# Attention block of a perceiver kernel: turns and attended values interleaved with other products

### What is the reference?

```python
x = x + _L0_xattn_ref(_layernorm(x), ctx_1024, Wq, Wk, Wv, Wo, gq, gk)   # 16 heads of 128, 1601 keys
x = x + _L0_attn_ref(_layernorm(x), w_attn, b_attn, w_proj, b_proj)
x = x + _L0_ffn_ref(_layernorm(x), w_gate_up, w_proj)

# _L0_attn_ref: 16 heads of 32, 64 tokens for each of 8 batches
q, k, v = split(x @ w_attn + b_attn, 3)
att = einsum('bhqd,bhkd->bhqk', q, k) * hd ** (-0.5)
att = softmax(where(causal, att, -inf))
out = einsum('bhqk,bhkd->bhqd', att, v)
return out @ w_proj + b_proj

# _L0_ffn_ref, with ternary weights
gate, up = split(x @ wq_gu.T, 2)
return rms_norm(silu(gate) * up) @ wq_p.T
```

### What was edited?

TensorE: the last output products of the first block (tile 3) go between the turns `y_turn(0)` and `y_turn(1)` and behind them. `attend` is split into the turn of a group (`p_turn`) and the attended values of a group (`attend`), and between them stand parts of `values(3)` and of the output products of the tiles before. The output product alternates between banks 1 and 7 instead of 7 alone. VectorE: the subtraction of the maximum is done for all four tiles before the split of the last weights, and the statistics are separated from the additions. Exponentials keep their whole-tile form and change place. Weights block 2 (the first of the down product) is widened before the third block starts by ScalarE (slot 2), GpSimd (slots 1 and 3) and VectorE (slot 0, at the start of that block); `late_block` leaves it out of the loop. `sc` moves to another place in SBUF, clear of the widened blocks.

```diff
+        def late_block(f):
+
+            j, fc = f // 4, f % 4
+            if fc == 0:
+                return 3 * j + 2 if f > 0 else None
+            return 3 * (j + 1) + fc - 1 if fc < 3 and j + 1 < NJ else None
...
-        A_BANKS = (6, 0)
+        A_BANKS, OUT_BANKS = (6, 0), (1, 7)
...
-            for m, heads in ((0, (13, 14)), (1, (13, 14)), (0, (15,)), (1, (15,)), (2, (13, 14, 15)), (3, (13, 14, 15))):
-                value_output(m, heads)
+            for m in range(2):
+                value_output(m, (13, 14))
+                value_output(m, (15,))
+            value_output(2, (13, 14, 15))
...
+                if parts[-1] == KD - 1:
+                    done.then_inc(v_mm, 1)
...
-            def attend(m):
...
-            def output(m):
+            def p_turn(m, g):
+                if g == 0:
+                    pe.wait_ge(diag_top, m + 1)
+                    pe.wait_ge(diag_low, m + 1)
+                if m == 0 and g < 2:
+                    pe.wait_ge(qk_biased, 2 * NQK)
+                else:
+                    pe.wait_ge(pT_copied, 4 * m + g - 1)
+                for h in range(4):
+                    t = pe.transpose(bank(4 + g % 2)[:, h * P:(h + 1) * P], p_diag[:, m % 2, 4 * g + h, :], ident[:])
+                t.then_inc(pT_turned, 1)
+
+            def attend(m, g):
+                pe.wait_ge(pT_copied, 4 * m + g + 1)
+                if g == 0:
+                    pe.wait_ge(v_biased, max(m + 1, MT - 1))
+                    if m == 1:
+                        pe.wait_ge(causal_scaled, 4 * MT)
+                    elif m > 1:
+                        pe.wait_ge(aT_lo_done, m - 1)
+                for h in range(4):
+                    head = 4 * g + h
+                    done = pe.matmul(
+                        bank(A_BANKS[m % 2])[h * SD:(h + 1) * SD, g * P:(g + 1) * P],
+                        v_nat[:, m, head * SD:(head + 1) * SD], pT[:, g, h * P:(h + 1) * P],
+                        start=True, stop=True)
+                done.then_inc(attend_mm, 1)
+
+            def output(m, parts):
                 cols = slice(m * P, (m + 1) * P)
-                pe.wait_ge(aT_lo_done, m + 1)
-                if m == 0:
-                    pe.wait_ge(wa_lo_done, 4 * KD)
-                    pe.wait_ge(v_biased, MT)
-                else:
-                    pe.wait_ge(x2_done, m)
-                for k in range(KD):
-                    done = products(pe, bank(7), aT_hi[:, k, cols], aT_lo[:, k, cols], wa_hi[:, 1, k], wa_lo[:, 1, k],
-                                    k == 0, k == KD - 1)
-                done.then_inc(proj_mm, 1)
+                if parts[0] == 0:
+                    pe.wait_ge(aT_lo_done, m + 1)
+                    if m == 0:
+                        pe.wait_ge(wa_lo_done, 4 * KD)
+                        pe.wait_ge(causal_scaled, 4 * MT)
+                    elif m == 1:
+                        pe.wait_ge(v_biased, MT)
+                    else:
+                        pe.wait_ge(x2_done, m - 1)
+                for k in parts:
+                    done = products(pe, bank(OUT_BANKS[m % 2]), aT_hi[:, k, cols], aT_lo[:, k, cols],
+                                    wa_hi[:, 1, k], wa_lo[:, 1, k], k == 0, k == KD - 1)
+                if parts[-1] == KD - 1:
+                    done.then_inc(proj_mm, 1)
...
             y_turn(0)
+            value_output(3, (13, 14))
             y_turn(1)
+            value_output(3, (15,))
             for j in range(NQK // 2):
                 qk_chunk(0, j)
             y_turn(2)
             y_turn(3)
             for j in range(NQK // 2, NQK):
                 qk_chunk(0, j)
+            qk_chunk(2, 0)
             causal_scores(0)
-            for j in range(NQK // 2):
+            for j in range(1, NQK // 2):
                 qk_chunk(2, j)
             causal_scores(1)
             for j in range(NQK // 2, NQK):
                 qk_chunk(2, j)
-            values(0)
+            every = range(KD)
+            values(0, every)
             causal_scores(2)
-            values(1)
-            values(2)
+            values(1, every)
             causal_scores(3)
-            values(3)
-            for m in range(MT):
-                attend(m)
-                if m >= 1:
-                    output(m - 1)
-                if m >= 2:
-                    z_turn(m - 2)
-            output(MT - 1)
+            values(2, every)
+
+            p_turn(0, 0)
+            p_turn(0, 1)
+            values(3, (0, 1))
+            attend(0, 0)
+            p_turn(0, 2)
+            attend(0, 1)
+            p_turn(0, 3)
+            values(3, (2,))
+            attend(0, 2)
+            attend(0, 3)
+            for m in range(1, MT):
+                p_turn(m, 0)
+                p_turn(m, 1)
+                if m == 1:
+                    values(3, (3,))
+                else:
+                    output(m - 2, (2, 3))
+                attend(m, 0)
+                p_turn(m, 2)
+                attend(m, 1)
+                p_turn(m, 3)
+                if m == MT - 1:
+                    z_turn(0)
+                output(m - 1, (0, 1))
+                attend(m, 2)
+                attend(m, 3)
+            output(MT - 2, (2, 3))
+            z_turn(1)
+            output(MT - 1, every)
...
             add_value_output(0)
+            y_stats(0)
             add_value_output(1)
             y_normalise(0)
+            y_stats(1)
+            low_wa(1, KD - 1)
             y_normalise(1)
+            low_turned(0, 2, yT_hi, yT_lo, 1)
             add_value_output(2)
-            low_turned(0, 2, yT_hi, yT_lo, 1)
             low_turned(1, 3, yT_hi, yT_lo, 1)
+            y_stats(2)
             add_value_output(3)
+            y_stats(3)
             y_normalise(2)
             y_normalise(3)
             low_turned(2, 2, yT_hi, yT_lo, 1)
             low_turned(3, 3, yT_hi, yT_lo, 1)
+            dve.wait_ge(consts, 14)
+            dve.tensor_copy(mask[TQ:P], mask_b[TQ:P]).then_inc(mask_done, 1)
             causal_shifted(0)
             causal_probs(0)
             for k in range(KD):
                 low_wa(2, k)
             causal_shifted(1)
             value_bias(0)
+            causal_shifted(2)
             causal_probs(1)
             value_bias(1)
-            causal_shifted(2)
             value_bias(2)
+            causal_shifted(3)
+            causal_probs(2)
             for k in range(KD):
                 low_wa(3, k)
+            low_aT(0)
             value_bias(3)
-            causal_shifted(3)
-            for m in range(MT):
-                if m + 2 < MT:
-                    causal_probs(m + 2)
-                dve.wait_ge(aT_hi_done, m + 1)
-                cols = slice(m * P, (m + 1) * P)
-                low_part(dve, aT_lo[:, :, cols], bank(A_BANKS[m % 2]).rearrange("p (k t) -> p k t", k=KD),
-                         aT_hi[:, :, cols]).then_inc(aT_lo_done, 1)
-                if m >= 2:
-                    z_normalise(m - 2)
-                if m >= 1:
-                    output(m - 1)
-                if m >= 3:
-                    low_turned(m - 3, 2 + (m - 3) % 2, zT_hi, zT_lo, 2)
-            z_normalise(MT - 2)
-            low_turned(MT - 3, 2 + (MT - 3) % 2, zT_hi, zT_lo, 2)
-            output(MT - 1)
-            z_normalise(MT - 1)
-            low_turned(MT - 2, 2 + (MT - 2) % 2, zT_hi, zT_lo, 2)
-            low_turned(MT - 1, 2 + (MT - 1) % 2, zT_hi, zT_lo, 2)
+            low_aT(1)
+            output(0)
+            causal_probs(3)
+            z_stats(0)
+            low_aT(2)
+            z_normalise(0)
+            output(1)
+            z_stats(1)
+            z_normalise(1)
+            low_turned(0, 2, zT_hi, zT_lo, 2)
+            low_aT(3)
+            output(2)
+            z_stats(2)
+            low_turned(1, 3, zT_hi, zT_lo, 2)
+            z_normalise(2)
+            output(3)
+            z_stats(3)
+            low_turned(2, 2, zT_hi, zT_lo, 2)
+            z_normalise(3)
+            low_turned(3, 3, zT_hi, zT_lo, 2)
 
 
             dve.wait_ge(proj_mm, MT)
             dve.wait_ge(attend_mm, 4 * MT)
+            dve.tensor_copy(wt[:, 2, 0], w_bf[:, 2, 0]).then_inc(wide_dve, 1)
...
             causal_exp(2)
-            for m in range(MT):
...
+            def copy_turned(m, g):
+                act.wait_ge(pT_turned, 4 * m + g + 1)
+                if m > 0:
+                    act.wait_ge(attend_mm, 4 * (m - 1) + g + 1)
+                act.copy(pT[:, g], bank(4 + g % 2)).then_inc(pT_copied, 1)
+
+            def high_aT(m):
                 act.wait_ge(attend_mm, 4 * (m + 1))
                 act.copy(aT_hi[:, :, m * P:(m + 1) * P], bank(A_BANKS[m % 2]).rearrange("p (k t) -> p k t", k=KD)).then_inc(
                     aT_hi_done, 1)
-                if m >= 2:
-                    if m == 2:
-                        act.wait_ge(causal_mm, MT)
-                    widen(m - 2, 1)
-                if m >= 3:
-                    act.wait_ge(v_mm, MT)
```

(139 more changed lines are left out.)

### What did one profiled run look like?

How to read it: one execution, slowest core, us unless ns; L and a number is a source line. 1 busy time by engine, 2 the same in 40 slices (tenths; PEclk the granted TensorE clock), 3 DMA queues, 4 the chain that set the end, 5 groups by cost and what they waited for, 6 DMA issues and landing times.

```text
span 1518.9 us, 22001 instructions
## 1 busy us (share of the span) xinstructions
PE 1476.3 (97%) x6890; PEld 1196.3 (79%) x6926; DVE 1242.5 (82%) x1944; ACT 976.5 (64%) x3657; POOL 165.6 (11%) x120
## 2 busy tenths in 40 slices
PE   7999999999999999999999999999999998998898
PEld 5777778888888888888888888888888877886787
DVE  7648888888898988899889988988898999767443
ACT  4666667666676776667767766776776766634332
POOL 3210000002000200020010002000200211022242
PEclk9999999999999999999999999999999999999999
DMA  5532221211221111112111211211011143550000
GB/s 182 175 128 70 70 70 49 62 42 49 67 66 35 59 62 56 45 52 67 52 45 56 71 50 32 76 49 42 24 63 41 38 145 129 197 222 1 1 1 28
DMA packets 86515, 105.19 MB, mean 69 GB/s; under 512 B 7289, under 2 KB 67713, under 8 KB 85377
## 3 DMA queue, kind: packets, MB, share of 16 engines
q1 hardware_dynamic: 79104, 96.46, 19.8%
q10 hardware_dynamic: 7296, 7.34, 1.5%
HBM read 81.24 MB, written 22.54 MB: 68 GB/s over the span
## 4 chain that ended last, share of the span: by engine, by line
PE 79%; DVE 12%; ACT 3%; issue 3%; DMA 1%; POOL 0%; SPq 0%; ACTq 0%; DVEq 0%; POOLq 0%; another core or an unknown queue 0%
PE ps L36 25%; PE ps L37 24%; PE ps L38 24%; DVE ring L1108 3%; PE ps L876 2%; PE ps L875 2%; DVE p_lo L42 1%; ACT ps L1637 1%; PE ps L893 1%; PE ps L894 1%; DMA wq_raw<-in_wq 1%; DVE ring L1079 1%; DMA gain<-in_gq 0%; ACT recip L1674 0%; DVE q_n L1011 0%
## 5 line engine op out<-in xcount | busy, mean ns | idle before, releaser
L1637 ACT ACTIVATE ps<-ps 123x128 f32<-123x128 f32 (+1 forms) x1248 | 324.9, 260 | 133.7 <-PE ps L38 133.7
L36 PE MATMUL ps<-wk_hi,cT_hi 128*128 128x512 f32 x832 | 328.9, 395 | 4.2 <-ACT ps L1637 2.8
L37 PE MATMUL ps<-wk_lo,cT_hi 128*128 128x512 f32 x832 | 325.9, 392 | 0.0
L38 PE MATMUL ps<-wk_hi,cT_lo 128*128 128x512 f32 x832 | 323.9, 389 | 0.0
L1637 ACT ACTIVATION_READ_ACCUMULATOR ps<-ps 123x1 f32 (+1 forms) x1248 | 230.8, 185 | 0.0
L36 PEld LDWEIGHTS ps<-wk_hi,cT_hi 128*128 128x128 f32 x832 | 156.2, 188 | 41.7 <-issue 5.7
L38 PEld LDWEIGHTS ps<-wk_hi,cT_lo 128*128 128x128 f32 x832 | 156.3, 188 | 34.2
L37 PEld LDWEIGHTS ps<-wk_lo,cT_hi 128*128 128x128 f32 x832 | 156.6, 188 | 32.2
L36 PE MATMUL ps<-fq_hi,cT_hi 128*128 128x512 f32 x416 | 162.2, 390 | 3.1 <-DVE w_scale L1197 3.1
L36 PE MATMUL ps<-p_hi,cn_hi 123*128 123x512 f32 (+1 forms) x400 | 164.7, 412 | 0.0
L38 PE MATMUL ps<-fq_hi,cT_lo 128*128 128x512 f32 x416 | 161.9, 389 | 0.0
(11 more groups left out here) (235 smaller groups left out, 2696.1 us busy)
## 6 DMA issues: line engine op xcount, KB each, us to landing
cT_raw<-in_ctxT SPq DMA_DIRECT2D x96, 128.0 KB, 3.4
cn_raw<-in_ctx SPq DMA_DIRECT2D x88, 123.0 KB
w_raw<-in_wguT SPq DMA_DIRECT2D x32, 256.0 KB, 2.7
qk_scratch<-folded ACTq DMA_DIRECT2D x8, 896.0 KB, 4.2
fq_raw<-qk_scratch SPq DMA_DIRECT2D x14, 512.0 KB, 3.8
pc_scratch<-pc_out SPq DMA_DIRECT2D x7, 1024.0 KB, 4.2
ternary_scratch<-w_out SPq DMA_DIRECT2D x48, 128.0 KB, 1.7
w_bf<-ternary_scratch SPq DMA_DIRECT2D x1, 6144.0 KB, 23.0
```

What stands on the lines that cost most here:

```text
L36: pe.matmul(dst, l_hi, r_hi, start=first, stop=False)
L37: pe.matmul(dst, l_hi, r_lo, start=False, stop=False)
L38: return pe.matmul(dst, l_lo, r_hi, start=False, stop=last)
L1637: done = act.activation(head, head, ACT.Square, accum_out=k_sum[0:n, i, g * GH + h:g * GH + h + 1])
```

### How fast was the old version?

| what | value |
|---|---|
| median of three runs | 1517.78 us (1516.58 to 1520.73) |
| profiled execution, its own time | 1521.99 us |
| its span, first to last instruction | 1518.9 us |
| mean granted clock of TensorE | 0.995 |
| busy: TensorE | 1476.3 us (97%) |
| busy: VectorE | 1242.5 us (82%) |
| busy: ScalarE | 976.5 us (64%) |
| busy: GpSimd | 165.6 us (11%) |

### What did the forecast say?

Only 1335 to 1435 us could move, where TensorE sets the end, with pauses other engines end and low clock behind them. Gains of 3, 5 and 3 us less 2 us for new waits gave 1509 us, range 1503 to 1515 us.

### What happened to the run time?

New time over old: 0.9969, so close to no change.

| | before | after |
|---|---|---|
| median | 1518.15 us (8 runs) | 1513.97 us (8 runs, 1512.94 to 1515.1) |
| ratio after to before | | 0.9969, 95% interval 0.9959 to 0.9979 |
| span of the profiled execution | 1518.9 us | 1510.7 us |

The change made the kernel 0.31% faster, 4.2 us by the medians and 4.7 us by the ratio (0.0031 x 1518). One of the eight runs before took 2099.51 us; the other seven lie between 1516.58 and 1522.00 us, and the ratio leaves it out. The two profiled executions differ by 8.2 us, more than the medians do; the first experiment shows why.

What follows compares the result with a forecast made beforehand.

Steps and rivals of the forecast that it cites:

- three places: Start of the query products, attention and down product: 3, 5 and 3 us expected back, 11 us in sum.
- early widening of weights block 2: At the down product: 2.5 us of waiting and 1.2 us of slow products behind it; 3 us taken as won.
- The start of the query products: 2.3 us wait for the turned tile's low part, about 1.3 us of low clock; nine moved products win 3 us.
- The attention: 4.1 us of waits for copies of turned groups, 2.6 us of low clock; the weave wins 5 of 6.7 us.
- The 2 us left for new waits: Allowance of 2 us, taken off the 11 us, for new waits on the reordered VectorE and GpSimd.
- The clock terms: Losses to TensorE's low clock behind waits: 1.3 us at query products, 2.6 us in attention, 1.2 us at down product.
- The strongest way to the other side: Finer weave stops TensorE at every group; 48 output products at 0.43 us give 1525 us; chance of slower 0.05.

Runs made afterwards that it cites:

- the first experiment: The kernel before, unchanged, measured again for a second trace: median 1518.89 us of ten runs, ratio 1.0 (0.9991 to 1.0009).

### Why was the prediction right in its direction and half right in its size?

The forecast was 1509 us, 9 us less, from three places; the median came out 4.2 us less (4.7 us by the ratio of 0.9969), inside the range but at its upper end.

**The main cause of the gain is the early widening of weights block 2, the first that the down product of the third block needs.** With that alone put back, the kernel took 1518.59 us, ratio 1.0001 to before: as much as the change had won. The forecast took 3 us for it, 2.5 us of wait and 1.2 us of low clock with something taken off. Measured were 4.6 us by the medians and 4.9 us by the ratios. The mechanism was right; the term was undersized. In the two traces the wait itself is 2.2 us and what was lost behind it 1.6 us instead of 1.2 us. The other 0.9 us of the traced difference were lost earlier, at the output products; whether they belong to the edit or to the execution is open.

**The start of the query products was right in kind and sized somewhat high.** The forecast took 3 us for nine products moved between and behind the first turns, where TensorE had waited for the low part of the turned tile. With them alone put back the kernel took 1516.05 us, 2.1 us more than changed (1.7 us by the ratios, 0.998 against 0.9969), and the wait for the turned tile rose from 0.7 to 2.2 us. The intervals of the two ratios overlap a little, so the size is less sure than the wait.

**The attention was the wrong step.** The forecast took 5 us there: the weave (value and output products put between the turns and the attended values of a group) was to fill 4.1 us of waits for ScalarE's copies of turned groups and to win back 2.6 us of clock. It had the row that speaks against it, VectorE busy 16.65 of 17 us just ahead, and said that the first output product could hardly start earlier, but counted the filled waits as won all the same. TensorE's products were drawn forward and then it stood still for 4.2 us, until VectorE had finished the probabilities of tile 2, the four splits of the output weights and the low part of the first attended tile. With the weave alone undone the kernel took 1512.72 us, 1.25 us less than with it; the ratios 0.9964 and 0.9969 have intervals that overlap, so the weave is worth nothing that can be told. As a remainder, the gain of 4.7 us less 4.9 us (0.0032 x 1518, block 2) and 1.7 us (the start) leaves about -2 us for the rest of the change. This is worked out by difference and not measured by itself, it takes the parts to add up, and each ratio is known to 1.5 us only; the first pair of traces would put it at 1.1 us won. Either way it is far from 5 us.

**The 2 us left for new waits were too few, and the cause of the new wait is shown.** The new order on VectorE put the four splits (the low parts of the output weights) behind the probabilities of tile 2. There they meet GpSimd, which multiplies the lower diagonal of that tile, and take 4.19 us; before they took 2.49 us, while GpSimd had nothing to do. With GpSimd held back until the splits were done, all else unchanged, they took 2.48 us, the wait fell to 2.5 us and the kernel took 1512.13 us, 1.8 us less. With the splits and the low part put ahead of those probabilities the wait was gone and the kernel took 1510.17 us, ratio 0.9946. So the order on VectorE was worth 3.8 us (3.5 us by the ratios), and the meeting with GpSimd half of it or more (1.8 us by the medians, 2.6 us by the ratios). The Trainium skill, on the page "SBUF — State Buffer", section "Who interferes with whom", says that a VectorE instruction with two SBUF inputs contends with a GpSimd instruction that reads SBUF. The traces agree: 4.19 against 2.48 us for the splits, and 4.75 against 1.90 us for the diagonal. How the time is lost stands at the end.

**The trace of before was a long draw.** The clock terms were read from one execution. Its span of 1518.9 us is longer than all ten of the same program measured later (1513.9 to 1518.4 us, median 1516.2 us). A second trace has the same waits, but in 1385 to 1400 us its clock was 0.89 and that of the first 0.77. At the output products (1394 to 1407 us) the forecast's 2.6 us of lost clock, from a clock of 0.80, would have been 1.0 us from the second trace (0.92); at the other two places the two traces agree. The Trainium skill, on the page "TensorE: Matmul & The Clock Gate", Part 1, says that the number of matmuls at the low clock differs from run to run of one kernel; these two traces bear that out.

**The strongest way to the other side did not come.** The forecast feared that a finer weave would hold the clock down through all 48 output products. It was 0.98 over 1394 to 1407 us, and low only behind the one long wait. Two other traces with the same weave had 0.91 and 0.76 in that window, but there too the clock was back at 1.00 within 7 us of the end of that wait.

### What carries over to other kernels?

Filling an engine's waits wins time only up to the next point that another engine paces; before a weave is priced, follow the busiest neighbour (here VectorE, 16.65 of 17 us) to the instruction that the next stage waits for, and move that one first. A wait on TensorE costs its own length and often some clock behind it. The clock part differs from wait to wait: the 16 us around a wait of 2.5 us had a clock of 0.89 in the kernel before (1424 to 1440 us), and the 15 us around one of 2.5 us had 1.00 in the kernel with GpSimd held back (1385 to 1400 us). It also differs between executions of the same program, so it should be sized from several of them. Where VectorE and GpSimd both read SBUF, look at the duration of each single instruction with and without the other at work before it is put into their common stretch; the total of a group hides which of them waited.

### What did the runs show of the hardware?

The same GpSimd multiply of 64 x 1024 took 1.90 us when VectorE's instructions beside it read only one operand from SBUF, 2.94 us when VectorE's own diagonal multiply (1.22 us) fell into it, and 4.75 us when the four splits did so too. GpSimd spans are rough, and the 1.90 us come from one trace; the other two repeat in several.

The splits one by one show how the time is lost. In the kernel after, while the diagonal runs (durations in ns: shortest, median, longest; then the fourth split by itself):

```profile
L42 DVE TENSOR_TENSOR wa_lo<-wa_raw,wa_hi x4: 676/677/2386, 1386.1 to 1387.9; 128x512 fp32r<-128x512 f32 x4
```

```profile
1387.87 2.39 DVE L42 TENSOR_TENSOR wa_lo<-wa_raw,wa_hi 128x512 fp32r<-128x512 f32 x1
```

With GpSimd held back:

```profile
L42 DVE TENSOR_TENSOR wa_lo<-wa_raw,wa_hi x4: 678/678/678, 1386.6 to 1388.5; 128x512 fp32r<-128x512 f32 x4
```

Three of the four splits took 0.68 us, as without GpSimd; only the fourth was long, 2.39 us from 1387.87 us on. GpSimd's multiply began at 1384.97 us, just behind VectorE's (1384.92 us), and ended at 1389.72 us. From the start of the fourth split to that end are 1.85 us, about the 1.90 us that the multiply takes without such work beside it, and the 2.90 us before are about what it took longer (4.75 - 1.90). So the two engines did not slow each other down: it reads as GpSimd standing still through VectorE's multiply and three splits, and then the fourth split standing still until GpSimd had finished. The Trainium skill's page "SBUF — State Buffer" ("Who interferes with whom") calls the port pair that the two share an exclusive lock; these durations agree. Why GpSimd came in ahead of the fourth split and not of an earlier one, no run shows; in the trace of before, where four other splits met the diagonal of tile 0, it was the second split that took 2.39 us.
